# DLRM tower on one core: tables picked as an upper half and two byte parts instead of three floating-point parts, the last two picked fields by halves of the batch

## What was changed

A table is picked as three exact integer-like parts: the upper bf16 half as before, and the two lower bytes. ACT now makes both byte parts (`take_rest`: byte 1 times 256 as bf16; `take_low`: byte 0 as bf16), straight from the table, for whole tables but the first. The upper half adds up in one bank (`picked`), the two byte parts in another (`picked_low`, the banks `acc`). ACT writes the upper 16 bits of `vecs` (`place_high`), DVE the lower 16 bits as unsigned integers (`place_low`). DVE no longer subtracts. Fields 6 and 7 of the found ones are picked in two jobs of 256 samples; Gram products of tiles 0 and 1 wait for the first 8 jobs only, and the second jobs stand behind `grams(0, 0)`. Of the 15 spare products that stand among the tiles, 2 are left; second-layer and pair products of tile 1 stand earlier in PE's order, and some copies are dealt differently to ACT and DVE.

```diff
-        rest = sb("rest", [P, 2, words])
+        rest = sb("rest", [P, 2, words], BF16)
-        sent_ids, picked = acc[0], top
+        sent_ids, picked, picked_low = acc[0], top, acc
...
+            return table[m][:, words].bitcast(U8).rearrange("p (n b) -> p n b", b=4)[:, :, b]
...
-                dve.tensor_tensor(rest[:, m % 2, half_words(i)], table[m][:, half_words(i)],
-                                  upper_half(table[m][:, half_words(i)]), ALU.subtract).then_inc(rest_made, 1)
...
-                dve.tensor_tensor(low[:, m % 2, half_words(i)], rest[:, m % 2, half_words(i)],
-                                  upper_half(rest[:, m % 2, half_words(i)]), ALU.subtract).then_inc(low_made, 1)
+            def place_low(m, h=None):
+                dve.wait_ge(high_placed, job(m, h) + 1)
+                dve.wait_ge(rows_picked, job(m, h) + 1)
+                dve.tensor_copy(vec_lows()[:, job_tiles(h), :, 1 + len(GATHERED) + m].rearrange("d t p -> d (t p)"), picked_columns(picked_low[m % 2], h)
+                     ).then_inc(low_placed, 1)
...
-            def place_picked(m):
-                act.wait_ge(rows_picked, m + 1)
-                copy(vecs[:, :, :, 1 + len(GATHERED) + m].rearrange("d t p -> d (t p)"), picked[m % 2][:, :]
-                     ).then_inc(picked_placed, 1)
+            def place_high(m, h=None):
+                act.wait_ge(high_picked, job(m, h) + 1)
+                copy(vec_halves(1)[:, job_tiles(h), :, 1 + len(GATHERED) + m].rearrange("d t p -> d (t p)"), picked_columns(picked[m % 2], h)
+                     ).then_inc(high_placed, 1)
...
+                act.activation(rest[:, m % 2, words], table_bytes(m, words, 1), ACT.Copy, scale=256.0).then_inc(rest_made, 1)
...
+                act.activation(low[:, m % 2, words], table_bytes(m, words, 0), ACT.Copy).then_inc(low_made, 1)
...
-                    pe.wait_ge(picked_placed, len(FOUND))
+                    pe.wait_ge(high_placed, len(FOUND) if t < tiles // 2 else JOBS)
+                    pe.wait_ge(low_placed, len(FOUND) if t < tiles // 2 else JOBS)
...
-            pick_high(6, 0, 8)
-            transposes(1, 1)
-            pick_rest(6, 0)
-            pick_rest(6, 1)
+            pick_high(6, 0, 8, 0)
+            pick_rest(6, 0, 0)
+            pick_low(6, 0, 0)
             transposes(1, 2)
-            pick_low(6, 0)
-            pick_low(6, 1)
-            pick_high(7, 0, 8)
+            pick_high(7, 0, 8, 0)
+            pick_rest(7, 0, 0)
+            pick_low(7, 0, 0)
+            pick_high(6, 0, 4, 1)
             transposes(1, 3)
...
+            grams(0, 0)
+            pick_high(6, 4, 8, 1)
+            pick_rest(6, 0, 1)
             transposes(1, 4)
-            grams(0, 0)
-            spare_products(acc[0], 4)
             grams(0, 1)
+            pick_low(6, 0, 1)
+            pick_high(7, 0, 6, 1)
+            grams(1, 0)
             transposes(2, 0)
-            spare_products(acc[0], 1)
-            grams(1, 0)
+            pick_high(7, 6, 8, 1)
+            pick_rest(7, 0, 1)
+            pick_low(7, 0, 1)
+            grams(1, 1)
             transposes(2, 1)
-            spare_products(acc[0], 7)
-            grams(1, 1)
...
             transposes_last(1)
-            spare_products(top[1], 3)
+            second_layer_begun(1)
+            second_layer_ended(1, 0)
+            second_layer_ended(1, 1)
             transposes_last(2)
-            second_layer_begun(1)
```

More of the change, by code:

```diff
@@ L10 @@
 I16 = mybir.dt.int16
+U16 = mybir.dt.uint16
+U8 = mybir.dt.uint8
 ALU = mybir.AluOpType
@@ L24 @@
 CHUNKS = 8
+SPLIT = 2
+JOBS = len(FOUND) + SPLIT
 PIECES = 4
@@ L72, with job, job_tiles @@
 LAST_GATHERS = [lanes for n in range(len(LAST_TURNS)) for lanes in gather_lanes(n)]
+def job(m, h):
+    if h is None:
+        return m
+    return m + h * SPLIT
+def job_tiles(h):
+    return slice(0, 4) if h is None else slice(2 * h, 2 * h + 2)
 def spare_rows():
@@ L192, in dlrm @@
         rows_picked = sem("rows_picked")
-        picked_placed = sem("picked_placed")
+        high_picked = sem("high_picked")
+        high_placed = sem("high_placed")
+        low_placed = sem("low_placed")
         transposed = sem("transposed")
@@ L210, in dlrm, with part_words, parts_made @@
         block = ctx.enter_context(nc.Block())
-        def half_words(i):
-            return slice(i * words // 2, (i + 1) * words // 2)
+        def part_words(m, i):
+            return slice(i * words // 2, (i + 1) * words // 2) if m == 0 else slice(0, words)
+        def parts_made(m, i):
+            return i + 1 if m == 0 else m + 2
         def wait_table(eng, m, c):
@@ L221, in wait_table, with chunk_rows, picked_columns, table_bytes @@
                 eng.wait_ge(pieces_loaded[c * PIECES // CHUNKS], 16)
-        def chunk_rows(m, c):
-            return onehot[:, m % 2, c * batch:(c + 1) * batch]
+        def chunk_rows(m, c, h=None):
+            if h is None:
+                return onehot[:, m % 2, c * batch:(c + 1) * batch]
+            return onehot[:, m % 2, c * batch + h * batch // 2:c * batch + (h + 1) * batch // 2]
+        def picked_columns(bank, h):
+            return bank[:, :] if h is None else bank[:, 0:batch // 2]
+        def table_bytes(m, words, b):
+            return table[m][:, words].bitcast(U8).rearrange("p (n b) -> p n b", b=4)[:, :, b]
+        def vec_halves(h):
+            return vecs.bitcast(BF16).rearrange("d t p (n h) -> d t p n h", h=2)[:, :, :, :, h]
+        def vec_lows():
+            return vecs.bitcast(U16).rearrange("d t p (n h) -> d t p n h", h=2)[:, :, :, :, 0]
         def upper_half(words):
@@ L424, in _ @@
             compare(0, 7)
[L425 to L428, removed]
             compare(1, 0)
@@ L432, in _ @@
             compare(1, 3)
+            place_low(0)
             compare(1, 4)
@@ L473, in _ @@
             compare(4, 7)
-            take_rest(4, 1)
+            find_last()
+            sum_weights(0)
+            sum_weights(1)
+            sum_weights(2)
             compare(5, 0)
-            take_low(4, 0)
-            take_low(4, 1)
-            place(dve, dve.tensor_copy, 0, 3)
             compare(5, 1)
-            take_rest(5, 0)
-            take_rest(5, 1)
-            take_low(5, 0)
+            place_low(3)
             compare(5, 2)
-            take_low(5, 1)
             compare(5, 3)
@@ L489, in _ @@
             compare(5, 7)
+            sum_weights(3)
             compare(6, 0)
+            place_low(4)
             compare(6, 1)
@@ L496, in _ @@
             compare(6, 6)
-            take_rest(6, 0)
-            take_low(6, 0)
             compare(6, 7)
[L500 to L503, removed]
+            place_low(5)
             compare(7, 0)
@@ L508, in _ @@
             compare(7, 4)
-            take_rest(7, 0)
             compare(7, 5)
-            take_rest(7, 1)
-            take_low(7, 0)
-            take_low(7, 1)
             compare(7, 6)
             compare(7, 7)
-            sum_weights(1)
-            sum_weights(2)
-            sum_weights(3)
+            place_low(6, 0)
+            place_low(7, 0)
             lay_over(0, 0, 0)
@@ L526, in _ @@
             lay_over(0, 1, 2)
+            place(dve, dve.tensor_copy, 2, 0)
             lay_over(1, 0, 0)
@@ L530, in _ @@
             lay_over(1, 0, 2)
+            place_low(6, 1)
+            place_low(7, 1)
+            lay_over(1, 1, 0)
             lay_over(1, 0, 3)
-            lay_over(1, 1, 0)
+            lay_over(1, 1, 1)
             place(dve, dve.tensor_copy, 2, 2)
-            lay_over(1, 1, 1)
             lay_over(1, 1, 2)
@@ L537, in _ @@
             first_layer(0)
+            first_layer(1)
             place(dve, dve.tensor_copy, 2, 4)
@@ L542, in _ @@
             lay_over(2, 0, 2)
+            place_last(dve, dve.tensor_copy, 1)
             lay_over(2, 0, 3)
-            place_last(dve, dve.tensor_copy, 1)
             lay_over(2, 1, 0)
@@ L549, in _ @@
             lay_over(2, 1, 3)
-            first_layer(1)
             lay_over(3, 0, 0)
+            place_last(dve, dve.tensor_copy, 5)
             lay_over(3, 0, 1)
-            place_last(dve, dve.tensor_copy, 4)
             lay_over(3, 0, 2)
             lay_over(3, 0, 3)
-            place_last(dve, dve.tensor_copy, 5)
+            keep(1)
             first_layer(2)
-            keep(1)
             place_last(dve, dve.tensor_copy, 7)
@@ L563, in _ @@
             lay_over(3, 1, 2)
+            lay_over(3, 1, 3)
             keep(2)
-            lay_over(3, 1, 3)
             first_layer(3)
@@ L575, in _, with take_rest, take_low @@
             copy(wanted[:, 0, :], sent_ids[:, :]).then_inc(first_wanted_made, 1)
-            def place_picked(m):
-                act.wait_ge(rows_picked, m + 1)
-                copy(vecs[:, :, :, 1 + len(GATHERED) + m].rearrange("d t p -> d (t p)"), picked[m % 2][:, :]
-                     ).then_inc(picked_placed, 1)
+            def place_high(m, h=None):
```

(126 more changed lines are left out.)

39 lines of the change are left out of this document (7 added, 32 removed).

## The program it belongs to

```python
e = jnp.stack([tbl_0[ids[:, 0]], ..., tbl_25[ids[:, 25]]], axis=1)     # 512 x 26 x 128
combined = jnp.concatenate([dense[:, None, :], e], axis=1)              # 512 x 27 x 128
interactions = jnp.einsum('bnd,bmd->bnm', combined, combined)
z = jnp.concatenate([dense, interactions[:, TRIU_I, TRIU_J]], axis=1)   # 128 + 351
h = jnp.concatenate([z, dense], axis=1)                                 # 607
h = jnp.maximum(h @ W_top1 + b_top1, 0.0)                               # 512
h = jnp.maximum(h @ W_top2 + b_top2, 0.0)                               # 256
y = h @ W_top3                                                          # 1
```

## The kernel as it stood

| what | us |
|---|---|
| median of three runs (lowest, highest) | 114.23 (113.75, 115.56) |
| the profiled execution: its time, its span | 114.91, 113.1 |
| PE busy, 20 to 40, 40 to 50, 50 to 60, 60 to 70 | 20.0 of 20, 9.75, 8.35, 6.48 of 10 |
| ACT busy, 0 to 50 | 18.7 of 50 |
| DVE: `compare` 64 times, `take_rest` and `take_low` together | 20.8, 21.4 |
| ACT copy of 128x512 from PSUM to `vecs` | 1.2 each |
| the last gather starts on POOL; median from issue to landing of the tile 3 gathers | 95.60; 2.6 |

### One profiled run, no edit

How to read it: one execution, slowest core, us unless ns; L and a number is a source line. 1 busy time by engine, 2 the same in 40 slices (tenths; PEclk the granted TensorE clock), 3 DMA queues, 4 the chain that set the end, 5 groups by cost and what they waited for, 6 DMA issues and landing times.

```text
span 113.1 us, 3861 instructions
## 1 busy us (share of the span) xinstructions
PE 98.5 (87%) x1574; PEld 66.5 (59%) x1574; DVE 80.1 (71%) x254; ACT 58.1 (51%) x170; POOL 72.8 (64%) x79
## 2 busy tenths in 40 slices
PE   3899699999999999999674939989996798998992
PEld 3633254545555445444552638988784697884990
DVE  1396999999799999920069998963497769785021
ACT  4200405774403707711899997834598569483211
POOL 2777777877777787777767776777777777100000
PEclk9999999999999999999999999999999999999999
DMA  1899999999951112112212322122122112100000
GB/s 53 204 332 383 383 383 398 409 382 395 255 170 45 51 52 46 46 46 62 58 48 52 74 54 52 46 71 51 52 58 64 52 46 61 38 0 6 0 0 1
DMA packets 6802, 14.08 MB, mean 124 GB/s; under 512 B 3073, under 2 KB 4097, under 8 KB 6402
## 3 DMA queue, kind: packets, MB, share of 16 engines
q1 hardware_dynamic: 4482, 9.13, 23.0%
q0 software_dynamic: 2304, 4.72, 15.4%
HBM read 13.84 MB, written 0.00 MB: 122 GB/s over the span
## 4 chain that ended last, share of the span: by engine, by line
POOL 54%; issue 17%; PE 16%; DMA 5%; DVE 4%; POOLq 1%; ACT 1%
POOL rows L279 49%; POOL last_rows L285 5%; PE acc L787 5%; PE gram L770 5%; DMA last_rows<-joined,last_at 3%; PE top L801 2%; DVE pair_dots L395 2%; PE top L808 2%; DMA ids_sb<-in_ids_dram 2%; PE turned L739 1%; PE top L815 1%; POOLq L118 1%; DVE vecs L304 1%; ACT pair_dots L572 1%; DVE y_sb L415 1%
## 5 line engine op out<-in xcount | busy, mean ns | idle before, releaser
L279 POOL DMA_INDIRECT rows<-in_tbl_dram,ids_sb x54 | 55.1, 1020 | 17.5 <-issue 16.2
L395 DVE COPY_PREDICATED pair_dots<-over,gram 27x64 f32<-27x64 int32 (+2 forms) x128 | 27.0, 211 | 12.3 <-ACT pair_dots L572 10.2
L572 ACT ACTIVATE pair_dots<-gram 27x64 f32<-27x64 f32 (+1 forms) x128 | 26.6, 208 | 8.5 <-PE gram L770 3.5
L354 DVE TENSOR_SCALAR onehot<-wanted,row 128x512 bf16<-128x512 int16 x64 | 20.8, 384 | 3.6 <-ACT wanted L572 1.7
L572 ACT ACTIVATE vecs<-turned 128x512 f32<-128x512 f32 (+3 forms) x15 | 14.9, 1022 | 11.6 <-PE turned L730 11.5
L285 POOL DMA_INDIRECT last_rows<-joined,last_at x18 | 17.0, 943 | 5.5 <-issue 5.5
L572 ACT ACTIVATE vecs<-top 128x512 f32<-128x512 f32 x8 | 9.7, 1212 | 20.8 <-PE top L717 20.8
L703 PE MATMUL top<-onehot,table 128*128 128x512 bf16 x64 | 15.7, 379 | 1.6 <-DVE onehot L354 1.4
L787 PE MATMUL acc<-pair_dots,w_pair 128*128 128x128 f32 x128 | 15.6, 278 | 0.8 <-DVE pair_dots L395 0.8
L787 PEld LDWEIGHTS acc<-pair_dots,w_pair 128*128 128x128 f32 x128 | 14.7, 192 | 1.7 <-issue 1.7
L710 PE MATMUL top<-onehot,rest 128*128 128x512 bf16 x64 | 15.3, 379 | 0.1
(11 more groups left out here) (42 smaller groups left out, 71.7 us busy)
## 6 DMA issues: line engine op xcount, KB each, us to landing
table<-chunks SPq DMA_DIRECT2D x7, 512.0 KB, 10.4
pair_dots<-dense_rows SPq DMA_DIRECT2D x1, 1024.0 KB, 15.9
w_pair<-pair_weights SPq DMA_DIRECT2D x1, 1024.0 KB, 18.4
w_again<-dense_weights SPq DMA_DIRECT2D x1, 1024.0 KB, 21.3
wanted<-ids_by_field SPq DMA_DIRECT2D x1, 896.0 KB, 7.4
rows<-in_tbl_dram,ids_sb POOLq DMA_INDIRECT x54, 3.7
table<-chunks SPq DMA_DIRECT2D x4, 128.0 KB, 2.6
w_sb<-in_W_top_dram SPq DMA_DIRECT2D x1, 512.0 KB
```

Source lines behind the costliest of these rows:

```text
L279: pool.indirect_dma_start(out=rows[:, t, n, :], out_offset=None, in_=tables[f], in_offset=bass.IndirectOffsetOnAxis(ap=ids_sb[:, t, f:f + ...
L354: dve.tensor_scalar(chunk_rows(m, c), wanted[:, m, :], row[:, c:c + 1], None, ALU.is_equal).then_inc(onehot_made, 1)
L395: last = dve.copy_predicated(dot_cells(t, h, q, g, j, w - j), rows_over.to_broadcast([N, w - j, HALF]), gram_cells(t, h, q, RUN * g + j - ...
L572: return act.activation(dst, src, ACT.Copy)
```

## Forecast, written ahead of the run

The prediction took POOL's 72 gathers and PE with its copies to set the end: 4 us from POOL, 0.5 to 1 from PE's order, less a little for ACT's load, so 114.2 - 4.6 = 109.6 us, range 107.6 to 113.0.

## Measured

New time over old: 1.074, so slower.

The changed kernel takes 122.39 us (122.16 to 122.77) against 114.2 before: ratio 1.074, interval 1.067 to 1.081. It is 8.2 us slower; 4.6 us faster was forecast.

A forecast was written before the change was run, and what follows sets the result against it.

The forecast's parts named there:

- The gathers bound the end, and 4 us of their stretching goes: POOL's 54 gathers: stretched beside DVE's subtractions by 4.2 us; about 4 us of it goes, on the path.
- PE is about 4 us earlier at tile 2: PE at tile 2: about 4 us earlier, as second halves of fields 6 and 7 fill idle time behind tile 0's Gram.
- the 0.5 to 1 us that the sum took off for PE's order: PE's order of work: the gain of 0.5 to 1 us counted beside the 4 us from POOL.
- The picks keep their columns, and tile 1's second layer leaves the tail: PE: pick columns unchanged; tile 1's second layer leaves the stretch behind the last gathers, worth perhaps 1 us.
- ACT may fall behind: ACT in the picks: 16 byte copies make PE wait, picks end some 8 us later, about 117 us; slower had chance 0.08.

## Looking back

### Why the prediction was wrong

**The main cause.** The kernel became 8.2 us slower (114.2 to 122.4) because PE's work between 66 and 100 us came later, and the part of this that the runs show most clearly is the new order, about 4 us. Tile 0's pair products (the matmuls of the laid pairs with the first layer's weights) write the PSUM bank in which the lower halves of the fields picked by halves add up, so they wait until DVE has copied the last of these. In the changed kernel DVE ends at 70.74 us and they start at 70.85, before at 69.45. In five of its seven variants, too, they start 0.1 us behind that copy. Besides, 16 pair products of tile 1 (1.9 us) now stand ahead of tile 2's Gram. With 100 one-column matmuls in an early wait, which move all later instructions of PE and removed its long pauses, the kernel took 121.0 us (1.040 to 1.074 of before); with DVE's last two copies two steps earlier and those products of tile 1 back behind the Gram as well, 117.1 (1.018 to 1.029). What each of the two gives alone, and what they give without the 100 matmuls, was not measured.

The second cause is PE's instruction supply: instructions arrive in blocks of 256 (16 KB), and a block that starts inside dense Gram products stopped PE for up to 2.2 us in the changed kernel. Moving the blocks alone gave little with 100 matmuls (1.074 to 1.057, with overlapping intervals) and about 4 us with 64 (1.036, 1.017 to 1.055), so its share is not settled. In tile 1's Gram the two causes hide each other, for the pause ends at 70.2 us and DVE's copies at 70.7. Half the clock behind a standstill adds 1.6 us there (16 pair products in 3.4 instead of 1.8 us), but with ten spare products put back one execution at full clock throughout still took 119.6 us. The last 2.7 us, from 117.1 to the kernel before, are not settled.

**"The gathers bound the end, and 4 us of their stretching goes."** The mechanism was right, its place in the sum wrong. In the profile of the changed kernel the 54 gathers take 55.1 us as before, because two of them took 2.4 and 2.8 us; the other 52 average 961 ns. What stretched those two was not tested. In the three variants whose PE instructions were moved by 100 matmuls, the 54 gathers average 951 to 955 ns (51.4 to 51.6 us), and the last gather starts at 92.0 to 92.1 us instead of 95.6. The forecast 4 us came to 3.5. But those kernels are no faster than the one before: PE reaches the last transpositions long after the rows have landed (in the fastest of them at 103.0 us, with the last gather begun at 92.1).

**"PE is about 4 us earlier at tile 2."** This step failed, and with it the 0.5 to 1 us that the sum took off for PE's order: PE is 5.4 us later (tile 2's Gram at 83.8 us, before 78.4). The forecast filled PE's idle time with the moved second halves as if nothing hung on them. It did not follow their results through DVE (two copies of 1.2 us each that stand behind two lay-over steps) to the bank that the pair products need, nor what moving 16 pair products (1.9 us) ahead of a Gram does to ACT and DVE, which work from that Gram. The later start of tile 0's pair products (1.4 us), the half clock in them (1.6) and the moved products (1.9) make up 4.9 of the 5.4 us.

**"The picks keep their columns, and tile 1's second layer leaves the tail."** Tile 0's Gram did start earlier, by 2.4 us (52.1, before 54.5). The second layer's 16 matmuls moved ahead of tile 3's transpositions as forecast; since PE was late by then, they brought nothing that the trace shows.

**"ACT may fall behind" was the forecast way to the other side.** ACT was loaded even more than feared: its byte copies took the 1.0 us each that were estimated, but its copies of picked fields went from 1.2 to 2.5 us because they now write 2-byte words, and it was busy for all of 20 to 40 us. Yet tile 0's Gram came earlier, and with 4-byte writes back (1.2 us each) the ratio to before fell only from 1.074 to 1.062. The kernel did become slower, by another way than this.

**What no step looked at.** Where the blocks of instructions fall was taken as given. The same 64 one-column matmuls in the kernel before, in a stretch where PE lost no time by them, took it from 114 to about 123 us (1.078, 1.068 to 1.088). With these 64 in both, the changed kernel is the faster of the two (1.036 against 1.078 of the kernel before as it stands). Taking 15 spare products out of the kernel before took nothing (0.999). A change that adds or removes instructions ahead of dense code moves these boundaries too, and a single time then mixes its worth with their luck.

### What to carry to other kernels

Where PE runs long stretches of very short matmuls, look for idle time "on issue" inside a group and count the instructions between such pauses; if they stand a fixed number apart, test a change at two or three shifts of the instruction stream (some one-column matmuls in an early wait) before believing its time. When work is moved into an engine's idle time, follow its result through the copies of the other engines to whatever waits for the same buffer. Two waits that end together hide each other: take both away before judging either.

### What the runs showed of the hardware

- PE's pauses inside groups end at instructions whose distance is a multiple of 256, and each follows the start of a 16 KB instruction load, in the changed kernel by 2.4 to 2.9 us (62.08 to 64.50, 67.29 to 70.17, 95.14 to 97.79). The Trainium skill, "Runtime: NRT & Kernel Launch", section "Instruction fetch mechanics", gives 16 KiB blocks of 256 instructions, and the trace agrees. It calls the cost of crossing a boundary "mostly hidden"; here the traces differ, with pauses of up to 2.2 us in Gram products in the changed kernel and of 0.45 us in pair products, where 16 of them had been moved across a boundary.
- In the changed kernel the granted clock was 1.00 up to 71.0 us and 0.50 from 71 to 74, after PE had stood still from 68 to 70.2 us: 1.2 instead of 2.4 GHz. With six recorded spare products ahead of the same group and a pause of 1.54 us it stayed at full speed.
- A copy of 128x512 from PSUM into words 108 bytes apart took 1.21 us on ACT in 4-byte words and 2.51 us in 2-byte words; DVE took 2.49 us in 2-byte words, and 1.16 us for a copy of transposed rows of the same size in 4-byte words.
- POOL's 54 gathers averaged 1,020 ns in the kernel before, whose DVE subtracts, and 951 to 965 ns in six variants of the changed kernel, whose DVE does not. In the changed kernel itself and in the one with pair products moved into Gram groups, two gathers of 2.1 to 2.8 us each brought the mean to 1,021 and 1,011 ns.
